# Four GNN layers on one core: GpSimd waits for each group of seven gathers or scatters in the GCN rounds

### What does this kernel compute?

```python
loops = jnp.arange(n)
src, dst = concatenate([edge_index[0], loops]), concatenate([edge_index[1], loops])
deg = segment_sum(ones_like(dst), dst, n)
dis = where(deg > 0, rsqrt(deg), 0.0)
norm = dis[src] * dis[dst]
for _ in range(4):                                   # the GCN rounds
    h = x @ W
    agg = segment_sum(h[src] * norm[:, None], dst, n) + b
    mu, var = agg.mean(-1, keepdims=True), agg.var(-1, keepdims=True)
    x = (agg - mu) * rsqrt(var + 1e-5) * gamma + beta
```

### What does the change do?

After each group of seven indirect DMAs in a round's pass, GpSimd waits on the semaphore that these DMAs raise, until the group has landed, before it issues the next. The order of the DMAs, their number, the buffers and all other engines are as before.

```diff
@@ gather(j): own rows, first pass only
                         pool.indirect_dma_start(out=mine[:, s, c, 0:D + 2], out_offset=None, in_=own,
                                                 in_offset=bass.IndirectOffsetOnAxis(t.t_row_d[:, at + c:at + c + 1], 0)
                                                 ).then_inc(own_ok[s], 16)
+                        if c % CT == CT - 1:
+                            pool.wait_ge(own_ok[s], (i * T + c + 1) * 16)
@@ gather(j): rows of the table
                         pool.indirect_dma_start(out=got[:, n, c - b * CT, :], out_offset=None, in_=table,
                                                 in_offset=bass.IndirectOffsetOnAxis(idx[:, at + c:at + c + 1], 0)
                                                 ).then_inc(gathered[n], 16)
+                    pool.wait_ge(gathered[n], (i + 1) * 16 * CT)
@@ scatter(j)
                     pool.indirect_dma_start(out=t_out, out_offset=bass.IndirectOffsetOnAxis(t.put_t[:, at + c:at + c + 1], 0),
                                             in_=yt[:, s, c, :], in_offset=None, bounds_check=NP - 1,
                                             oob_is_err=False).then_inc(put_done[s], 16)
+                    if c % CT == CT - 1:
+                        pool.wait_ge(put_done[s], (i * T + c + 1) * 16)
```

### What did one profiled run look like?

The page is one execution under the profiler, slowest core; times in us unless marked ns, Lnnn a source line. Parts: engine busy times, 40 slices in busy tenths (PEclk is TensorE's granted clock), DMA queues, the critical chain, the costliest instruction groups (busy, mean ns, idle before and its releaser), DMA issues. The chain is left out here.

```text
span 12391.2 us, 101665 instructions
## 1 busy us (share of the span) xinstructions
PE 5126.4 (41%) x22423; PEld 3551.4 (29%) x22423; DVE 6186.0 (50%) x12511; ACT 2380.9 (19%) x4147; POOL 8047.3 (65%) x7868
## 2 busy tenths in 40 slices
PE   2808994000000344455566778533300222642245
PEld 1402321000000344354444556422200222432234
DVE  8921115677878544475555779633333222431127
ACT  0102221022222211132232333200000000210035
POOL 1857774776767777736676766577767777057740
PEclk9959996555555555576676777655555555755568
DMA  4402222444545211286555656422222121621137
GB/s 186 166 9 58 58 56 79 153 150 149 165 151 166 72 41 41 63 284 168 156 166 161 206 172 193 120 62 58 55 67 69 36 35 34 187 79 23 23 127 253
DMA packets 997764, 1393.96 MB, mean 112 GB/s; under 512 B 590769, under 2 KB 691941, under 8 KB 991306
## 3 DMA queue, kind: packets, MB, share of 16 engines
q1 hardware_dynamic: 698424, 1037.48, 26.2%
q0 software_dynamic: 277408, 257.07, 10.1%
q10 hardware_dynamic: 21746, 97.60, 1.9%
HBM read 830.92 MB, written 695.12 MB: 123 GB/s over the span
## 5 line engine op out<-in xcount | busy, mean ns | idle before, releaser
L2532 POOL DMA_INDIRECT r_got<-state,comb_src x1176 | 1219.8, 1037 | 447.0 <-issue 350.5
L328 POOL DMA_INDIRECT payload_or_bias_rows<-payload,place x784 | 934.0, 1191 | 667.2 <-POOLq L520 259.3
L1330 POOL DMA_INDIRECT hop_got<-edges_b,next_col x784 | 791.4, 1009 | 271.7 <-issue 238.0
L1330 POOL DMA_INDIRECT hop_got<-edges_a,next_col x784 | 784.3, 1000 | 265.2 <-issue 238.2
L1569 PE MATMUL hop_ps_into<-hop_out,span_s 128*128 128x256 f32 (+1 forms) x10 | 5.6, 661 | 2046.8 <-DVE hop_out L1462 2046.0
L1333 POOL DMA_INDIRECT gin_got<-x,t_col x392 | 374.7, 956 | 500.8 <-SPq L1244 381.6
L1509 ACT COPY hop_got<-hop_zeros 128x1792 f32<-128x1792 f32 x224 | 377.4, 1685 | 1516.1 <-DVE hop_ps_msg L1413 1105.2
L1462 DVE SCALAR_TENSOR_TENSOR hop_out<-hop_out,hop_runs_now,hop_ps_msg 128x256 f32<-128x256 f32 x1176 | 565.5, 481 | 51.0
L1569 PEld LDWEIGHTS hop_ps_into<-hop_out,span_s 128*128 128x128 f32 x10 | 2.5, 312 | 2049.2 <-DVE hop_out L1462 2048.3
L1340 POOL DMA_INDIRECT sum<-hop_out,put_s x392 | 432.1, 1102 | 119.5 <-issue 119.5
L2540 POOL DMA_INDIRECT x<-r_yt,put_t x392 | 403.9, 1030 | 143.9 <-issue 118.9
(11 more groups left out here) (695 smaller groups left out, 16620.1 us busy)
## 6 DMA issues: line engine op xcount, KB each, us to landing
edges_a<-hop_out SPq DMA_DIRECT2D x112, 896.0 KB, 4.2
edges_b<-hop_out SPq DMA_DIRECT2D x112, 896.0 KB, 4.3
hop_side<-x_dst SPq DMA_DIRECT2D x280, 224.0 KB, 4.1
r_in<-state SPq DMA_DIRECT2D x112, 448.0 KB, 4.9
r_own<-state SPq DMA_DIRECT2D x84, 448.0 KB, 5.5
g_rows<-r_gx SPq DMA_DIRECT2D x84, 448.0 KB, 2.9
own<-first_y SPq DMA_DIRECT2D x56, 462.0 KB
xt<-first_second SPq DMA_DIRECT2D x56, 462.0 KB, 4.7
```

Of the source, the lines that this page charges most:

```text
L328: nc.gpsimd.indirect_dma_start(out=rows[:, n, :], out_offset=None, in_=t.pay, in_offset=bass.IndirectOffsetOnAxis(t.place[:, k, n:n + 1], ...
L1330: pool.indirect_dma_start(out=got[:, u, c, :], out_offset=None, in_=table, in_offset=at, bounds_check=EP - 1, oob_is_err=False).then_inc(g ...
L2532: pool.indirect_dma_start(out=got[:, n, c - b * CT, :], out_offset=None, in_=table, in_offset=bass.IndirectOffsetOnAxis(idx[:, at + c:at + ...
```

### What were the times without the change?

| what | value |
|---|---|
| median of three runs | 12393.0 us |
| the profiled execution | 12392.95 us, span 12391.2 us |
| GpSimd (POOL) busy | 8047.3 us, 65% |
| VectorE (DVE) busy | 6186.0 us, 50% |
| TensorE (PE) busy | 5126.4 us, 41% |
| ScalarE (ACT) busy | 2380.9 us, 19% |
| gathers of rounds two to four, L2532 | x1176, 1219.8 us busy |
| scatters of round four, L2540 | x392, 403.9 us busy |

### What did the forecast say?

GpSimd's back-to-back issues were taken to bound all rounds but round three, which VectorE leads. 280 pauses of 2.0 us (560 us) plus 15 us for round three, added to 12393 us, gave 12968 us, between 12840 and 13110.

### Faster or slower?

Slower: a run takes 4.6% more time than it did.

The kernel with the waits took 12946.34 us (median of eight runs), beside 12375.72 us for the kernel before on the same chips: a ratio of 1.046, 95% interval [1.0438, 1.0482], so some 571 us more. The profiled execution has a span of 12936.1 us, 544.9 us more than the profiled one of before.

What follows compares the result with a forecast made beforehand.

Steps and rivals of the forecast that it cites:

- The price of a pause: GpSimd's wait after every seventh transfer: 2.0 us each with the wake-up, 560 us over 280 pauses where GpSimd leads.
- the lower reading: At each pause, the 2.5 us landing counts from the start of the issue, leaving 1.55 us when the instruction ends.
- The forecast's lower bound: Whole kernel with pauses of 1.6 us in place of 2.0 us: about 12845 us.
- Round three's slack: In round three, where VectorE leads, 112 us of pauses fall into about 130 us of slack; 15 us added for uneven places.
- The way to the other side: Open transfers stretch 1,176 gathers by 90 ns; waits end it, pauses stay hidden: some 100 us won, 12290 us; faster 0.03.

### Why was the prediction right in its sum and not in all of its parts?

The prediction said: slower, 12968 us, within 12840 to 13110 us. Measured were 12946 us, a loss of 571 us where 575 us had been forecast.

- **The main cause.** GpSimd's own stream of issues, 1.25 us a transfer, sets the length of rounds one, two and four, and the waits put a hole into it after every seventh: in rounds one and two 165 pauses, 403 us above the 0.30 us that lie between issues anyway, while those passes grew by 422 us. With the same waits, each made for the group before instead of the one just issued, the kernel took 12334.4 us beside 12351.6 us without waits. So the wait for one's own latest transfer is the whole loss, and the wait as such costs nothing that can be measured.
- **The price of a pause** was put at 2.0 us, an estimate between 1.55 and 2.5 us from a landing of 2.5 us. Over the passes that GpSimd leads, 274 pauses were 2.45 us each, 2.15 us above the gap of 0.30 us that passes anyway and that the forecast had not taken off. The mean hides two kinds. Where the DMA engines are quiet, a pause between two gathers was 1.7 to 1.8 us; with the issue of 0.95 us that is 2.7 us from the start of the issue. So the landing of 2.5 us counts from the issue's start, which leaves some 0.2 us for the wake-up (an estimate from these figures), and the lower reading was the right one. The forecast's lower bound was also added up wrongly: 280 pauses of 1.6 us and 15 us for round three give 12856 us, not 12845. The Trainium skill's page "DMA: Bandwidth & Descriptors", section "Anatomy of one DMA — SWDGE (gpsimd) path", puts a transfer at about 2.0 us plus its bytes over 436 GB/s, which makes an estimate of about 2.1 us for 32 KB. The 2.5 us that the trace gives for a gather's landing are more, and the trace decides.
- **What was missed: the traffic.** In the middle of a chunk of round two the pause was 4.45 us in the mean, behind a burst of five 448 KB transfers; in one of them the DMA engines moved 280 GB/s. With the two loads among the five cut to 32 KB the pause at the same place was 2.2 us instead of 4.4, and round two took 649 us instead of 702 us; without waits the same cut moved the round by 2 us only. The Trainium skill's page "DMA: Bandwidth & Descriptors" says in its section "Rules for kernel authors" that transfers from different engines run on the same 16 DMA engines and interleave; the light loads agree with it.
- **By round,** the forecast was 224 us for round one, 112 us for round two, 15 us for round three and 224 us for round four; measured were 262, 160, 9 and 150 us. The first two were too low by the traffic: with light loads round one was 47 us shorter and round two 52 us, more than the 38 and 48 us that were missing. Round four was too high: its pauses cost 187 us above the gaps, but the issues became shorter by 31 us and waits for VectorE by 9 us. The errors cancelled, 86 us one way and 80 the other. That the sum fits within 4 us is luck.
- **Round three's slack held.** VectorE led there, busy for 547 of 600 us before, and 129 us of pauses above the gaps cost 9 us. They took the place of 78 us of waiting for VectorE above the gaps and of 32 us of waiting for the round's end, and the issues were 9 us shorter. With half the waits this round cost nothing at all (706.7 us beside 708.9 us).
- **The way to the other side** was that open transfers stretch some issues above 0.947 us, that the waits would end this and be hidden. The waits weren't hidden, and the traces put the stretch elsewhere. In round four the mean issue did fall, from 1.031 to 0.991 us, 31 us in all, but in rounds one and two the issues became 16 us longer. Before and after the change, every issue of the rounds that took over 0.1 us more than usual overlaps a 1.1 us SCALAR_TENSOR_TENSOR pass of VectorE. In round four these were 80 issues before and 45 after, and of the 633 and 638 issues that overlap no such pass none was stretched. Yet before the change nearly all of them had an earlier transfer open, which takes 2.5 us to land where the next issue starts after 1.25 us. By the traces, then, the waits moved GpSimd's issues against VectorE's passes; no run moved these passes alone.

### What carries over to other kernels?

A wait for a landing costs nothing when seven more issues lie between the DMA and the wait, and costs all that is left of the landing when it follows the DMA directly on the engine whose issues set the pace. Price such a wait by what else the DMA engines carry at that moment (1.75 us in quiet, 4.5 us behind a burst of large transfers here), and only in the stretches where the issuing engine leads; where another engine leads, first count the slack. When waits are taken out, don't keep the old price for those that stay: at the start of round two's chunks it rose from 1.74 to 2.87 us with half the waits, as the pauses moved towards other traffic.

### What did the runs show of the hardware that was not expected?

- A scatter of 128 rows to device memory landed sooner than a gather into on-chip memory, 2.2 us beside 2.5 us at the median. Before a gather, the pause behind a scatter was 1.46 us (38.0 us over 26) and behind a gather 1.77 us (51.3 us over 29).
- A pause before a scatter was longer than one before a gather: behind a gather 2.33 us (60.5 us over 26), 0.56 us more than before another gather, and behind a scatter, in the middle of a chunk, 2.50 us (70.1 us over 28). The runs don't tell why; in one pause of 2.37 us behind a gather the DMA engines moved 15 GB/s.
- GpSimd's issue of an indirect DMA takes longer beside some of VectorE's instructions. Two places of round four before the change, rows of both engines:

```profile
8413.13 0.95 POOL L2532 DMA_INDIRECT r_got<-state,comb_src  x1 [0.30 <-issue]
8413.25 1.09 DVE L2685 TENSOR_TENSOR r_v<-r_ps_g,r_stat 128x896 f32<-128x896 f32 x1
...
8415.54 1.09 DVE L2690 SCALAR_TENSOR_TENSOR r_r<-r_v,r_x 128x896 f32<-128x896 f32 x1
8415.64 1.82 POOL L2532 DMA_INDIRECT r_got<-state,comb_src  x1 [0.30 <-issue]
```

  The issue beside the TENSOR_TENSOR pass, which reads one tensor in PSUM (TensorE's result memory) and one in SBUF (the on-chip memory of all engines), takes 0.95 us. The one beside the SCALAR_TENSOR_TENSOR pass, with two tensors in SBUF, takes 1.82 us and ends 0.83 us after the pass. In round four before the change, 80 issues were over 0.1 us longer than usual (0.947 us for a gather, 0.985 us for a scatter), and each overlaps a 1.1 us pass of this second kind; none of the 633 that overlap none was as long. Whether it is the operation or where its operands lie, the traces don't tell.
